# The beginning of an eight-core transformer layer: more buffers for the diagonals, another order of write-backs, another place for the sums over the down matrix

**Profile.** The page is one execution under the profiler, slowest core; times in us unless marked ns, Lnnn a source line. Parts: engine busy times, 40 slices in busy tenths (PEclk is TensorE's granted clock), DMA queues, the critical chain, the costliest instruction groups (busy, mean ns, idle before and its releaser), DMA issues.

```text
span 3998.6 us, 62740 instructions; the slowest of 8 cores (3963.1 to 3998.6 us)
## 1 busy us (share of the span) xinstructions
PE 3551.3 (89%) x20791; PEld 1775.3 (44%) x20791; DVE 1815.7 (45%) x3829; ACT 1656.5 (41%) x3060; POOL 372.4 (9%) x562
## 2 busy tenths in 40 slices
PE   1066799999999999999999999999999999999789
PEld 0023434554455444554455444544455444544334
DVE  5524416661275406661275406661275406661343
ACT  3444436551365316551365316551365316551222
POOL 0101001100010002000010002000020002000100
PEclk9997799999999999999999999999999999999899
DMA  7899694865431463234531463234531463135213
GB/s 232 241 234 163 184 269 129 156 143 179 149 110 49 123 220 110 75 87 179 158 102 50 130 211 113 73 88 176 158 101 54 137 202 122 63 91 183 74 64 106
DMA packets 257295, 548.53 MB, mean 137 GB/s; under 512 B 172313, under 2 KB 172475, under 8 KB 224922
## 3 DMA queue, kind: packets, MB, share of 16 engines
q0 software_dynamic: 65888, 357.41, 30.5%
q1 hardware_dynamic: 189946, 170.33, 14.7%
q10 hardware_dynamic: 1152, 16.78, 1.5%
HBM read 502.84 MB, written 59.51 MB: 141 GB/s over the span
## 4 chain that ended last, share of the span: by engine, by line
PE 65%; DVE 11%; DMA 7%; DVEq 6%; issue 5%; ACT 4%; ACTq 2%; SPq 0%; POOL 0%; POOLq 0%
PE psD L1336 21%; PE psD L1549 13%; PE psD L830 7%; PE psD L1712 5%; PE psD L851 3%; PE psX L1728 3%; PE psY L1728 3%; DVE z L1597 2%; DMA s_cv<-dgb 1%; DMA dqb<-w_d 1%; DMA wsl<-w_g 1%; PE psX L1309 1%; PE psY L245 1%; PE psX L245 1%; DMA s_wq<-ring 1%
## 5 line engine op out<-in xcount | busy, mean ns | idle before, releaser
L1549 PE MATMUL psD<-ringq,yqf 128*128 128x512 fp8e4 x4096 | 997.7, 381 | 30.6 <-ACT tslc L1575 20.7
L1549 PEld LDWEIGHTS psD<-ringq,yqf 128*128 128x128 bf16 x4096 | 383.1, 98 | 391.7 <-issue 64.7
L1336 PE MATMUL psD<-ff,ring 128*128 128x512 bf16 x2048 | 468.3, 382 | 0.0
L830 PE MATMUL psD<-h,ring 128*128 128x512 bf16 x1536 | 376.5, 392 | 32.7 <-DMA ring<-w_v 22.0
L1346 ACT ACTIVATE hid<-psD,b1b 128x512 bf16<-128x512 f32 x128 | 87.9, 687 | 704.6 <-PE psD L1336 704.5
L1336 PEld LDWEIGHTS psD<-ff,ring 128*128 128x128 bf16 x2048 | 201.8, 99 | 245.9 <-issue 16.3
L1597 DVE SCALAR_TENSOR_TENSOR z<-psD,ystat,tslc 128x512 bf16<-128x512 f32 x256 | 191.8, 749 | 160.0 <-PE psD L1549 109.9
L1575 ACT ACTIVATE tslc<-psD,ystat 128x512 bf16<-128x512 f32 x256 | 175.6, 686 | 195.3 <-PE psD L1549 170.7
L830 PEld LDWEIGHTS psD<-h,ring 128*128 128x128 bf16 x1536 | 151.5, 100 | 225.0 <-issue 60.0
L1336 PE MATMUL psD<-h,ring 128*128 128x512 bf16 x1024 | 249.3, 387 | 1.0 <-DVE do_feat L263 1.0
L1336 PE MATMUL psD<-do_feat,ring 128*128 128x512 bf16 x1024 | 246.4, 384 | 0.0
(11 more groups left out here) (314 smaller groups left out, 5329.9 us busy)
## 6 DMA issues: line engine op xcount, KB each, us to landing
ring<-s_wf POOLq DMA_DIRECT2D x117, 1024.0 KB, 6.8
x<-x SPq DMA_DIRECT2D x16, 2048.0 KB, 12.3
ringq<-s_wg POOLq DMA_DIRECT2D x64, 512.0 KB, 3.5
ringq<-s_wu POOLq DMA_DIRECT2D x64, 512.0 KB, 3.5
ringq<-s_wd POOLq DMA_DIRECT2D x64, 512.0 KB, 4.1
ring<-s_cv POOLq DMA_DIRECT2D x48, 512.0 KB, 4.2
wsl<-w_g SPq DMA_DIRECT2D x8, 2048.0 KB, 33.2
wsl<-w_u ACTq DMA_DIRECT2D x8, 2048.0 KB, 32.4
```

Of the source, the lines that this page charges most:

```text
L830: i = e.matmul(ps[b][:, :], sl[:, k * 512 + (m % 4) * 128:k * 512 + (m % 4) * 128 + 128], h[:, k * 512:(k + 1) * 512], start=(k == 0), sto ...
L1336: i = e.matmul(ps[b][:, :], chunk(sl, k), part(k), start=(k == 0), stop=(k == 31))
L1549: i = e.matmul(ps[b][:, :], yqf[it % 2][:, k * 512 + t2 * 128:k * 512 + t2 * 128 + 128], sl[:, k * 512:(k + 1) * 512], start=(k == 0), sto ...
```

**Starting point.**

| | us |
|---|---|
| median of 3 runs (3983.90 to 4146.54) | 3984.66 |
| time of the profiled execution | 4000.48 |
| its span on the slowest core (core 7) | 3998.6 |
| spans of the 8 cores | 3963.1 to 3998.6 |
| PE busy | 3551.3 (89%) |
| DVE busy | 1815.7 (45%) |
| ACT busy | 1656.5 (41%) |

**Task.**

```python
# attention part, on h = layernorm(x)
q, k, v = [silu(causal_dwconv(h @ W, conv_w)) for each of W_q, W_k, W_v]   # 4 taps
beta    = sigmoid(h @ W_b)
delta   = delta_rule_chunkwise(q, k, v, beta, chunk=32)                    # 4 heads of 256
fir_s, fir_l = causal_dwconv(v, 3 taps), causal_dwconv(v, 31 taps)
hid     = gelu(concat([h, fir_s, fir_l, delta]) @ W_fuse1 + b_fuse1)
o       = rmsnorm(gated mix of fir_s, fir_l, delta, v by hid @ W_fuse2)
x       = x + o @ W_o
# feed-forward part, on h = layernorm(x)
def weight_quant(w):                       # for gate, up and down alike
    scale = 1.0 / clip(mean(abs(w)), 1e-5) # a mean over the whole matrix
    return clip(round(w * scale), -1, 1) / scale
x = x + bitlinear(silu(bitlinear(h, w_gate)) * bitlinear(h, w_up), w_down)
```

**Modification.**

- The diagonals get six buffers instead of two. Six of the ten blocks are made before the sums over the gate matrix, the last four one by one between the sums over the up matrix (before, eight blocks in pairs there). The four new buffers lie where the fp8 outputs of the quantization lie, so its first four casts to fp8 wait for the diagonals' writes.
- SyncE writes all six slots of the key, query and value weights back before it loads the first piece of the down matrix.
- The 16 pieces of the down matrix are summed in the delta rule only, alternately on VectorE and ScalarE. Before, VectorE did six during the projection, and in the delta rule the two did five each.
- Eight slots of W_fuse1 are cast early instead of five; the later casts are spread over every second load instead of two of three.

```diff
--- before.py
+++ after.py
@@ -95,7 +95,7 @@
     "ds_in": (4, 16), "ds_v": (1, 1), "ds_a": (1, 1), "ds_sum": (1, 1), "ds_sc": (1, 1), "onesd": (1, 16),
     "dq_in": (4, 16), "dq_mag": (1, 1), "dq_q": (1, 1), "dq_out": (4, 16),
     "rtau_e": (1, 1), "nw_b": (1, 1), "wq_sum": (1, 1), "wq_sc1": (1, 1),
-    "cdg": (1, 1), "dg_out": (2, 16), "wh_in": (2, 16), "dft_in": (1, 16),
+    "cdg": (1, 1), "dg_out": (6, 16), "wh_in": (2, 16), "dft_in": (1, 16),
 
     "ring": (NR, 16),
 
@@ -205,7 +205,7 @@
     dqb = [at(f"dqb{i}", k0, 2048, F32) for i, k0 in enumerate((24, 32, rb + 16, rb + 24))]
     dqo = [at(f"dqo{i}", 16 + 2 * i, 2048, F8) for i in range(4)]
     onesd, wqd = at("onesd", rb + 10, 132, F32), at("wqd", rb + 11, 24, F32)
-    dgb = [at(f"dgb{i}", 152 + 4 * i, 2048) for i in range(2)]
+    dgb = [at(f"dgb{i}", k0, 2048) for i, k0 in enumerate((152, 156, 136, 140, 144, 148))]
     dgf = [at(f"dgf{i}", 152 + 4 * i, 1024, F32) for i in range(2)]
     ajunk = at("ajunk", 160, 4096)
     onesb, onesf = at("onesb", 168, 128), at("onesf", 168.25, 132, F32)
@@ -279,7 +279,7 @@
 
     WORD = (0, 1, 2, 3, 6, 7, 4, 5)
     units = [(wi, key, u) for wi, key in enumerate("gu") for u in ((5, 6, 0, 1, 2, 3, 4, 7) if wi == 1 else WORD)]
-    EARLY = (4, 7, 10, 13, 15)
+    EARLY = (2, 4, 6, 8, 10, 12, 14, 15)
     casts = ([("f1", u) for u in EARLY] + [("f1", u) for u in range(16) if u not in EARLY]
              + [("o", u) for u in range(2)])
     BACK = [(key, u) for key in "kqv" for u in range(2)]
@@ -296,6 +296,9 @@
     N_CONST = len(CONSTS) + 11
     DG = [("h", n) for n in range(2)] + [("c", n) for n in range(6)] + [("s", n) for n in range(2)]
 
+    def dg_buf(i):
+        return i if i < 6 else i % 2
+
     def dg_dst(kind, n):
 
         if kind == "c":
@@ -312,10 +315,10 @@
         pool_ln(e, w, 0)
         for i, (kind, n) in enumerate(DG):
             w.wait_ge(*s["cdg"].at(i))
-            src = dgb[i % 2][:, 0:1024] if (kind, n) == ("s", 1) else dgb[i % 2][:, :]
+            src = dgb[dg_buf(i)][:, 0:1024] if (kind, n) == ("s", 1) else dgb[dg_buf(i)][:, :]
             if kind == "h":
-                src = dgf[i % 2][:, :]
-            e.dma_start(dg_dst(kind, n), src).then_inc(*s["dg_out"].mark(i, slot=i % 2))
+                src = dgf[i][:, :]
+            e.dma_start(dg_dst(kind, n), src).then_inc(*s["dg_out"].mark(i, slot=dg_buf(i)))
         for i in (len(DG) - 2, len(DG) - 1):
             w.wait_ge(*s["dg_out"].at(i))
 
@@ -372,6 +375,8 @@
                 w.wait_ge(*s["wq_mag"].at(g))
                 if g >= 4:
                     w.wait_ge(*s["wq_out"].at(g - 4))
+                else:
+                    w.wait_ge(*s["dg_out"].at(g + 2))
                 e.activation(qo[g % 4][:, :], wsl[units[g][2]][:, :], AF.Sign, bias=epsb[:, 3:4], scale=1.0,
                              saturate=False).then_inc(*s["wq_q"].mark(g))
 
@@ -432,13 +437,12 @@
         dve_ln(e, w, 0)
         for c in range(NC):
             dve_h(e, w, 0, c)
-        dve_dg(e, w, 0)
-        dve_dg(e, w, 1)
+        for g in range(6):
+            dve_dg(e, w, g)
         for wi in range(2):
             for n, u in enumerate(WORD[1::2]):
                 if wi == 1:
-                    dve_dg(e, w, 2 * n + 2)
-                    dve_dg(e, w, 2 * n + 3)
+                    dve_dg(e, w, n + 6)
                 w.wait_ge(*s["wq_in"].at(wi, u))
                 e.reduce_sum(wqa[:, wi * 8 + u:wi * 8 + u + 1], wsl[u][:, :], AXX, apply_absolute_value=True)
             e.drain()
@@ -461,8 +465,8 @@
 
     def dve_dg(e, w, g):
         kind, n = DG[g]
-        if g >= 2:
-            w.wait_ge(*s["dg_out"].at(g - 2))
+        if g >= 6:
+            w.wait_ge(*s["dg_out"].at(g - 6 if g < 8 else g - 2))
         if kind == "h":
             for half in range(2):
                 b = ("D0", "D1", "D2", "D3")[n * 2 + half]
@@ -472,13 +476,13 @@
             return
         for j in range(8 if (kind, n) == ("s", 1) else 16):
             f = (convw if kind == "c" else firw)[:, n * 16 + j:n * 16 + j + 1]
-            i = e.tensor_scalar(chunk(dgb[g % 2], j), cst["ident"][:, :], f, None, ALU.mult)
+            i = e.tensor_scalar(chunk(dgb[dg_buf(g)], j), cst["ident"][:, :], f, None, ALU.mult)
         i.then_inc(*s["cdg"].mark(g))
 
     NH = 16
     H1_AT = 7
-    DS_ACT = {9: 6, 16: 8, 23: 10, 30: 12, 37: 14}
-    DS_DVE = {12: 7, 19: 9, 26: 11, 33: 13, 39: 15}
+    DS_DVE = {3 + 5 * i: 2 * i for i in range(8)}
+    DS_ACT = {5 + 5 * i: 2 * i + 1 for i in range(8)}
 
     def sp_back(e, w, i):
         key, u = BACK[i]
@@ -490,11 +494,9 @@
 
         e.dma_start(onesd[0:1, 0:128], onesf_r[:, :]).then_inc(*s["onesd"].mark(0))
         e.dma_start(onesd[:, 128:129], onesf_c[:, :]).then_inc(*s["onesd"].mark(1))
-        for i in range(3):
+        for i in range(6):
             sp_back(e, w, i)
         for h in range(NH):
-            if h in (4, 5, 6):
-                sp_back(e, w, h - 1)
             if h >= 4:
                 w.wait_ge(*s["ds_a" if h - 4 in DS_ACT.values() else "ds_v"].at(h - 4))
             e.dma_start(dsb[h % 4][:, :], slot(w_hbm["d"], h // 2, 2048, h % 2 * 2048)
@@ -513,7 +515,7 @@
         e.drain().then_inc(*s["ds_a"].mark(h))
 
     def dve_d_total(e, w):
-        w.wait_ge(*s["ds_a"].at(14))
+        w.wait_ge(*s["ds_a"].at(15))
         e.reduce_sum(wqd[:, 16:17], wqd[:, 0:16], AXX).then_inc(*s["ds_sum"].mark())
 
     def pe_d_total(e, w):
@@ -683,7 +685,7 @@
                 for _ in range(len(EARLY)):
                     pool_cast(e, w, done)
                     done += 1
-            if it == 0 and late % 3 and done < len(casts):
+            if it == 0 and late % 2 and done < len(casts):
                 pool_cast(e, w, done)
                 done += 1
 
@@ -1865,8 +1867,6 @@
                 for g in range(4):
                     dve_k_squares(e, w, t, g)
                 dve_k_sum(e, w, t)
-                for h in range(6):
-                    dve_d_sum(e, w, h)
                 dve_v_take(e, w, t, 1)
                 dve_v_take(e, w, t, 3)
                 dve_vtail(e, w, t)
```

**Forecast.** PE was not taken as the limit in roughly the first 605 us, but quantization, weight waits and a chain of short steps. 8 + 22 - 9 + 5 = 26 us off 3984.66 gave 3959 us, range 3938 to 3982.

**After the run.** The kernel now needs 0.54% more time.

The changed kernel takes 4008.39 us (median of 5 runs). Its ratio to the kernel before, measured beside it, is 1.0054, with a 95% interval of 1.0033 to 1.0075: some 21 us slower, where 26 us faster had been forecast. The profiled execution took 4014.51 us, with a span of 4013.0 us on core 3, the slowest.

The account below looks back on a forecast made before the run.

Parts of the forecast that it names:

- The limits of each stage: Where the change acts PE is not the limit: preamble ends with up-matrix quantization, projection awaits weights, delta rule chains short steps.
- The projection's gain: Projection: with four down-matrix loads out of the write-back's way, PE loses most waits of 22.0 and 5.0 us; 22 us gained.
- The sums' own time in the delta rule: Delta rule: six more sums enter; all on the chain would cost some 13 us, a bit less than half costs 6.
- the term for late pieces: Delta rule: three more early casts crowd the DMA, whose share was 0.72 there; 3 us added to the loss.
- Fuse1's gain: First fuse1 stage: 13.4 us of 140 idle on PE at DMA share 0.97; three slots now bfloat16, 5 us gained.
- The way to the other side: Delta rule: sums cost all 13 us, eight pieces each stall 5 us, preamble gives nothing; about 4016 us.

**Why the prediction was wrong.**

The main cause: the changed kernel asks for pieces of the down matrix, 1 MB each, all through the first delta rule, just while eight float32-to-bfloat16 casts from HBM to HBM run two deep on GpSimd's queue. The two queues then got as many packets each through the DMA engines (224 and 221 in 47 us), but a cast's packet of 32 KB holds an engine for 4.6 us and a piece's of 8 KB for 0.6 us. The pieces then take up to 76.6 us to land, VectorE and ScalarE stand 46 to 51 us in front of their sums, and the delta rule, a chain of short steps through both engines, takes 188.8 us instead of 134.3. With one cast in flight instead of two, and nothing else altered, the waits are gone and the stage takes 141.9 us; the kernel took 3963.6 us in one run, beside 3982.08 of the kernel before, so some 18 of the forecast 26 us are there as soon as the pieces land in time.

Point by point:

- **The limits of each stage were read rightly for the preamble, and the size was too large.** The prediction had the last sum over the up matrix freed from the diagonals' writes and bound by the up matrix's loads, for 8 us. The last sum started 7.4 us earlier on the slowest cores and waited 10.49 us for its load, but on the median core only 3.0 us earlier, and the projection 4.1; the row was read on a core that started it late (216 us, against a median of 210). With the six buffers alone it was 1.8 us.
- **The projection's gain came.** Forecast 22 us, measured 21.5: with the loads of the down matrix out of the way of the write-backs, PE's wait for value weights fell from 22.0 to 3.7 us.
- **The sums' own time in the delta rule was roughly right.** Forecast 6 us for six more; with all 16 sums kept and twelve of their loads left out the stage took 141.8 us, 8.5 us over the 133.3 of the kernel with the diagonals' part of the change alone.
- **The failed step is the term for late pieces: 3 us forecast, about 47 measured.** The prediction took the mean DMA share of the stage, 0.72, as room to spare, and three more casts as a little crowding. The share was an average over a first part that is full while the casts run and a half-empty one behind. The trace of the kernel before shows it, core 7 in two stretches (last but one: the DMA share):

```profile
331.00:392.00 61.00, 41.19 (x307) 25.15 (x306) 38.79 (x68) 32.06 (x59) 4.85 (x10) 0.78 0.98 130
392.00:465.00 73.00, 46.04 (x369) 32.30 (x366) 45.30 (x79) 37.67 (x67) 0.00 (x0) 0.76 0.54 147
```

  In each line come window, length, busy time and count of PE, PEld, DVE, ACT and POOL, granted clock, DMA share and GB/s: a share of 0.98 while the casts ran, 0.54 behind them. And in the kernel before the four pieces that the first sums of the delta rule need had been loaded ahead of the casts, first used 26 us into the stage, so no wait showed there. The margin behind them was thin: the next two pieces landed 5.6 and 2.5 us before their sums. The change used those four up by the 34th us of the stage, and the next ones had to come through the casts.
- **Neither move was cheap, even by itself.** With both the delta rule took 188.8 us; with all the sums in it but five casts instead of eight, 167.5; with eight casts but the sums in their old places, 151.5; with neither, 133.3. The place of the sums alone costs 34 us, since it meets the five casts that were there already: with no early cast at all the changed kernel's stage took 141.8 us. The three more casts alone cost 18 us, and both moves together 55.5, only some 3 us more than the two added.
- **Fuse1's gain came.** Forecast 5 us, measured 6.0; with five early casts instead of eight it was gone again (140.8 us).
- **The way to the other side was named, and given too little.** The prediction priced it at eight stalls of 5 us, with 13 us for the sums and nothing gained in the preamble, 4016 us in all; the runs show waits of 12.3, 24.9, 11.2 and 0.9 us on the slowest core, 49.3 us together, much the same sum in fewer and longer waits. It stood outside the range that ended at 3982 us, though a row at hand spoke for it: the four pieces that the kernel before loaded beside the casts took 32.2 to 41.3 us to land on core 7, whose row for all 16 pieces is

```profile
DMA to landing us min/median/max: 12.1/27.3/41.3
```

By the measured terms the sum is -4.1 - 21.5 + 54.5 - 6.0 = +22.9 us to the end of fuse1 (that end itself comes 21.3 us later on the median core); the ratio of the timed runs, 1.0054, stands for about 21 us.

On the failed step the Trainium skill, page "DMA: Bandwidth & Descriptors", section "Issuing engines are not separate DMA queues", says that transfers started by different engines run on the same 16 DMA engines and interleave. The trace agrees: SyncE's queue had 15.4% of the engines' time beside the casts on GpSimd's, and 49.3% with one cast in flight.

Most of the eight times that a cast's packet holds an engine longer than a piece's is its size, four times as large: the 8 KB packets of the W_fuse1 loads into the ring, which cast as well and ran on the slowest core of the changed kernel from 302 to 314 us, took 0.9 us each. Open: whether casts made of smaller packets would let the pieces through at two in flight wasn't tried, nor was the version with one cast in flight timed more than once.

**What to carry to other kernels.**

- When transfers are moved to another stage, look up what else is in flight in that stretch and how long transfers took to land there, not the mean DMA share of the stage. Then ask for each engine that would now wait for them what chain it stands in: here sums whose total was not formed before 482 us held up the delta rule at 341, 360 and 392 us.
- Background copies on one queue can starve a latency-bound load on another. Here the number kept in flight decided it, more than how many there were: two deep the eight casts cost 47 us, one deep nothing that could be seen.
- Price each part of a change beside what already runs in the stretch that it enters. The place of the sums, 8.5 us where no piece came late, cost 34 us beside the five casts of the old kernel.

**What the runs showed of the hardware that had not been expected.**

- With casts two deep on GpSimd's queue and pieces queued on SyncE's, both queues moved the same number of packets (224 and 221 in 47 us), but 4.72 MB against 1.63 MB: packets of 32 KB, 4.6 us each, against 8 KB, 0.6 us each. The casts' packets took 87.9% of the engines' time. The total rate was 136 GB/s at a full DMA share; the trace counts 1 MB for a cast, what it writes, which reads 2 MB.
- With one cast in flight the rate was 205 GB/s, and every piece of the slowest core landed within 22.0 us where the longest had taken 76.6. The mean interval between casts rose only from 10.6 us to 14.8.
- PE's busy time in the delta rule was the same with and without the waits (91.50 us of 190, 90.42 of 138), while the mean granted clock was 0.68 in the stage with the waits and 0.76 without.
